# A graph layer and a gated delta-rule scan: who adds the two parts of the scan's output

## The chip, the cores and the metric

The kernel runs on one core of one Trainium2 chip. The metric is the device time of one execution in microseconds (us). The median of three runs of the kernel before is 1380.05 us (1379.79 to 1383.12).

## The reference

The input has 1250 rows of 512 values. A graph layer comes first: a normalisation, a message for each of 41250 edges, a sum of the messages by destination, and a gated update. Then comes a second normalisation and a layer with a recurrent state. It projects each row to queries, keys, values and gates for 8 heads of 64, routes each row to 2 of 4 experts, and keeps one 64x64 state S for each pair of expert and head:

```
def step(S, x):
    qt, kt, vt, bt, gt = x
    S = S * jnp.exp(gt)[..., None, None]
    kv = jnp.einsum('bhk,ebhkv->ebhv', kt, S)
    delta = (vt[None] - kv) * bt[..., None]
    S = S + kt[None, :, :, :, None] * delta[..., None, :]
    ot = jnp.einsum('bhk,ebhkv->ebhv', qt * scale, S)
    return (S, ot)
```

The outputs of the experts are summed with the routing weights, normalised, gated, projected by Wo and added to the input.

## The kernel before, in words

All data is float32. The rows are padded to 1280 and the recurrence is computed in NC = 40 chunks of C = 32 rows. A stage ahead of the scan has prepared, for each chunk, the inverse of a 32x32 system per head and expert (X_scratch), the masked attention matrices (A_scratch), keys and values (KV_scratch), and the decay factors. The scan then walks the chunks in order. It is the part that the change touches.

The 8 heads are worked on in two halves, hh = 0 and hh = 1, of 4 heads x 4 experts. The state of one half is 128 x 512. Each engine has its own instruction stream, written by hand in a fixed order; semaphores are the only link between them. An engine executes its stream in order, so a wait blocks everything behind it. For chunk c the streams are:

- TensorE, `chunk` (L999): `from_state(c, 0)` (L941: keys and queries times the state), `add_to_state(c-1, 1)` (L972), `from_queries(c-1, 0)` (L982), `attend(c-1, 0)` (L995: attention times the solved values), `solve(c, 0)` (L958), then the same with the halves exchanged: `from_state(c, 1)`, `add_to_state(c, 0)`, `from_queries(c-1, 1)`, `attend(c-1, 1)`, `solve(c, 1)`.
- VectorE: `residual` (L1375, L1378), `new_state` of the other half (L1390) and `update` (L1384) for each half. `residual` needs the first product of `from_state`, and its second instruction needs the chunk's keys and values to have been loaded (`kv_in`). `solve` needs `residual`, `update` needs `solve`, `add_to_state` needs `update`, `new_state` needs `add_to_state` and the decayed state, and the next chunk's `from_state` needs `new_state`. This ring is the recurrence.
- ScalarE: `update_back` (L664), `output_ready` (L669), `queries_back` (L657, four small copies that scale the query product), `stage_next` (L643). `output_ready` of half 0 waits, by `o_st`, for the DMA that has stored the output of two chunks earlier.
- GpSimd: `sum_queries` (L471, L473: sums the query products of the four experts into `qsum`) and `decay_state` (L461: 128x512, the state times its decay). The decayed state is made nearly a chunk ahead of its use.
- SyncE issues every DMA of the scan. `store_output` (L377) waits for `o_ok0` and `o_ok1` of chunk c and then issues four DMAs (L382). Behind every second chunk's wait stand the loads for two chunks ahead of need: four of X_scratch (L354), one of KV_scratch (L359), four of A_scratch (L364). Loads and stores are in one queue, in the order of `four_chunks` (L386).

The output of a chunk is `qsum` (the part from the state before the chunk) plus the attention product (the part from within the chunk). Before, both are added in PSUM: `from_queries` multiplies `qsum` by an identity matrix (128x128, into 128x64) with `start=True`, and `attend` accumulates its products on it. `output_ready` copies the sum to `osb`, and SyncE stores that.

The decay factors of the first stages of the layer use the semaphores `lg_pre`, `p_ok`, `ab_pre` and `ab_ok`. After the scan, the rows are normalised and projected in ten tiles.

Of the kernel before, what the change touches and what calls it, by code (L numbers as in the profile page):

```python
# [42 lines left out]
X = 4  # L43
# [36 lines left out]
def build(nc, io):  # L80
    with ExitStack() as ctx:
# [113 lines left out]
        qtmp = take(wreg, 5632, 128)  # L195
        state4, sdec4 = (x.rearrange("p (s h e v) -> p s h e v", s=2, h=2, e=X) for x in (state, sdec))
# [15 lines left out]
        for k, name in enumerate(("a", "b", "ax", "eb", "y")):  # L212
# [16 lines left out]
            "sm_mm", "lg_pre", "p_ok", "ab_pre", "ab_ok", "gw_ok", "gw_in", "vg_mm", "v_ok", "v_st0", "v_st1", "gt_ok", "gn_ok",  # L229
# [177 lines left out]
        def _(pool):  # L407
# [66 lines left out]

            decay_state(0, 0)
# [4 lines left out]
            with pool.Fori(0, NC // 2 - 1) as i:  # L480
                for q in (1, 0):
                    c = i * 2 + (2 - q)
                    sum_queries(c, q, 0)
                    decay_state(c, 1)
                    sum_queries(c, q, 1)
                    decay_state(c + 1, 0)
            for hh in range(2):
                sum_queries(NC - 1, 1, hh)
# [3 lines left out]
        def _(act):  # L492
# [66 lines left out]
            def routing_exp():  # L559
# [3 lines left out]
                act.wait_ge(S["lg_pre"], 1)  # L563
                nc.scalar.activation(rt["p"], rt["lg"], ACT.Exp).then_inc(S["p_ok"], 1)
                act.wait_ge(S["ab_pre"], 2)
# [105 lines left out]
            def chunk(c, q, n, stored, more=True):  # L671
# [3 lines left out]
                if n >= 2:  # L675
                    output_ready(c - 2, q, 1)
                queries_back(c, q, 0)
# [7 lines left out]
                queries_back(c, q, 1)  # L685
# [4 lines left out]
            for c in range(4):  # L690
                chunk(c, c % 2, c, None if c < 3 else 64)
            with act.Fori(2, NC // 2 - 1) as i:
                for q in range(2):

                    chunk(i * 2 + q, q, 4, i * 64 + (64 * q - 64))
            for q in range(2):
                chunk(NC - 2 + q, q, 4, 32 * NC + (64 * q - 128), q == 0)
# [828 lines left out]
```

## Time and profile before

| What | us |
|---|---|
| median of three runs | 1380.05 |
| the profiled execution's own time | 1381.66 |
| its span in the profile | 1379.9 |
| PE (TensorE matmul) busy in the span | 1198.0 (87%) |
| DVE (VectorE) busy | 847.0 (61%) |
| POOL (GpSimd) busy | 527.1 (38%) |
| ACT (ScalarE) busy | 507.8 (37%) |

The profile is of one execution, taken by the hardware profiler. A row of the timeline gives the start in us from the span's start, the duration, the engine, the line of the kernel, the operation with the tensors that it writes and reads, and in square brackets the idle time of the engine before it with what ended it. PEld is TensorE's weight load, SPq is SyncE's queue, and a DMA row is the time in which its instruction was issued, not the transfer. A chain of waits is followed backwards from the last instruction: at each step to what released it. PEclk is the clock that TensorE was granted, as a share of its full speed. Matmuls overlap, so their durations add up to more than the time between their starts.

### The profile page before, as it was taken

How to read it: one execution, taken by the hardware profiler on the slowest of the kernel's cores; microseconds unless marked ns; L12 is line 12 of the kernel's file. 1: busy time of each engine (PE TensorE's matmuls, PEld its weight loads, DVE VectorE, ACT ScalarE, POOL GpSimd, SP SyncE). 2: the span in 40 equal slices, each digit the busy share in tenths (PEclk: the TensorE clock that was granted, in tenths of full speed). 3: DMA queues.
4: the chain of work that ended last, by engine and by line, in shares of the span. 5: the costliest groups of instructions: out<-in, count | busy, mean ns of one | idle time of the engine just before them, and what ended most of it. 6: DMA issues, size and time to landing. Idle time of an engine off the chain costs nothing. (4 is left out here: it accounts for less than half of the span.)

```text
span 1379.9 us, 26418 instructions
## 1 busy us (share of the span) xinstructions
PE 1198.0 (87%) x7862; PEld 561.3 (41%) x7862; DVE 847.0 (61%) x1500; ACT 507.8 (37%) x1211; POOL 527.1 (38%) x666
## 2 busy tenths in 40 slices
PE   6899999999999679999999995777970199999979
PEld 3333333333333234444444543444430066666644
DVE  4456666666566400555454484787999866666676
ACT  1154455555455301222122234554110055555531
POOL 1277777777777300000000000543221166666620
PEclk9999999999999889999999998777995599999999
DMA  5488888888888432000000223577113134444411
GB/s 184 152 256 261 266 261 255 259 271 257 254 276 261 133 165 89 34 0 0 1 0 31 91 53 53 117 171 175 39 49 103 76 59 86 80 81 81 80 32 67
DMA packets 214505, 178.08 MB, mean 129 GB/s; under 512 B 159935, under 2 KB 175551, under 8 KB 214434
## 3 DMA queue, kind: packets, MB, share of 16 engines
q1 hardware_dynamic: 187266, 90.38, 23.9%
q0 software_dynamic: 25920, 84.96, 19.8%
q10 hardware_dynamic: 1248, 1.91, 0.4%
q8 instruction: 31, 0.51, 0.2%
q14 instruction: 40, 0.33, 0.1%
HBM read 147.91 MB, written 26.64 MB: 127 GB/s over the span
## 5 line engine op out<-in xcount | busy, mean ns | idle before, releaser
L428 POOL DMA_INDIRECT arena<-P_scratch,arena x324 | 308.7, 953 | 112.1 <-issue 84.1
L758 PE MATMUL psum<-arena 128*128 128x512 f32 x648 | 309.5, 617 | 20.6 <-DVE arena L1128 14.0
L520 ACT ACTIVATE arena<-arena 128x512 f32<-128x512 f32 x324 | 201.9, 630 | 200.9 <-DVE arena L1128 196.6
L1128 DVE TENSOR_TENSOR arena<-psum,arena 128x512 f32<-128x512 f32 x324 | 215.3, 688 | 97.8 <-DMA arena<-P_scratch,arena 49.6
L758 PEld LDWEIGHTS psum<-arena 128*128 128x128 f32 x648 | 113.9, 191 | 218.7 <-DVE arena L1128 117.3
L434 POOL MEMSET accT<- 128x512 f32 x1 | 0.5, 524 | 296.9 <-DVE xt L1198 296.9
L941 PE MATMUL psum<-accT,arena 64*32 64x256 f32 x1280 | 54.4, 397 | 68.3 <-DVEq L1360 68.3
L827 PE MATMUL psum<-arena 128*128 128x512 f32 x240 | 108.0, 593 | 0.6 <-ACT arena L539 0.6
L832 PE MATMUL psum<-arena,hT 128*128 128x512 f32 x240 | 107.9, 593 | 0.0
L461 POOL TENSOR_TENSOR arena<-accT,arena 128x512 f32<-128x512 f32 x79 | 82.3, 1042 | 50.5 <-issue 50.5
L657 ACT ACTIVATE accT<-psum,arena 128x64 f32<-128x64 f32 x320 | 74.4, 321 | 51.7 <-PE psum L941 51.7
L771 PE MATMUL psum<-arena 128*32 128x512 f32 x648 | 87.2, 610 | 3.9 <-ACT arena L520 3.9
L849 PE MATMUL psum<-arena,hT 128*128 128x512 f32 x160 | 79.2, 614 | 1.5 <-ACT hT L546 1.5
L925 PE MATMUL psum<-arena,hT 128*128 128x512 f32 x160 | 70.6, 604 | 4.2 <-DVE arena L1308 4.2
L1384 DVE TENSOR_TENSOR arena<-psum,arena 128x256 f32<-128x256 f32 x80 | 34.0, 425 | 61.0 <-PE psum L958 61.0
L832 PEld LDWEIGHTS psum<-arena,hT 128*128 128x128 f32 x240 | 45.7, 190 | 57.3 <-issue 57.3
L471 POOL TENSOR_TENSOR arena<-accT 128x128 f32<-128x128 f32 x80 | 36.4, 455 | 82.9 <-ACT accT L657 82.9
L827 PEld LDWEIGHTS psum<-arena 128*128 128x128 f32 x240 | 45.0, 190 | 54.3 <-issue 53.0
L664 ACT ACTIVATE arena<-psum 128x256 f32<-128x256 f32 x80 | 30.6, 383 | 95.2 <-DVE arena L1384 95.2
L972 PE MATMUL psum<-arena 32*64 32x256 f32 x632 | 53.3, 401 | 12.3 <-DVE arena L1384 8.8
L443 POOL TENSOR_TENSOR arena<-arena,fixed 128x256 f32<-128x256 f32 x20 | 13.4, 668 | 126.8 <-issue 102.2
L1181 DVE TENSOR_TENSOR arena<-psum,accT 128x1024 f32<-128x1024 f32 x10 | 12.2, 1225 | 79.2 <-PE psum L832 79.2
(210 smaller groups left out, 1716.1 us busy)
## 6 DMA issues: line engine op xcount, KB each, us to landing
arena<-ea_T SPq DMA_DIRECT2D x27, 768.0 KB, 6.0
arena<-P_scratch,arena POOLq DMA_INDIRECT x324, 3.8
L_scratch<-arena SPq DMA_DIRECT2D x40, 128.0 KB, 2.3
A_scratch<-arena SPq DMA_DIRECT2D x40, 128.0 KB, 1.7
arena<-KV_scratch SPq DMA_DIRECT2D x20, 256.0 KB, 3.0
accT<-X_scratch SPq DMA_DIRECT2D x80, 64.0 KB, 2.1
accT<-A_scratch SPq DMA_DIRECT2D x80, 64.0 KB, 2.5
arena<-wih_T SPq DMA_DIRECT2D x1, 3072.0 KB
```

The source lines that it names most:

```text
L428: nc.gpsimd.indirect_dma_start(pg[:, k % PGN, :], None, P_dram, bass.IndirectOffsetOnAxis(ap=srci[:, k:k + 1], axis=0)).then_inc(landed[k ...
L461: nc.gpsimd.tensor_tensor(sdec4[:, :, hh], state4[:, :, hh], GamC[:, :, bass.ds(c, 1), hh * X:(hh + 1) * X].rearrange("p s c n -> p s (c n ...
L520: nc.scalar.activation(rl[:, k % RLN, :], pg[:, k % PGN, :], ACT.Relu).then_inc(S["relu_ok"], 1)
L657: ins = nc.scalar.activation(qss[q][:, g_ * 64:(g_ + 1) * 64], psum[:, 4 * hh + 1, e * 64:(e + 1) * 64], ACT.Copy, scale=wGam[:, bass.ds(c ...
L758: nc.tensor.matmul(psum[:, k % RB, :], ea[:, k // LAST % 2, (k % LAST) * TP:(k % LAST + 1) * TP], a["w1e"], start=True, stop=True).then_in ...
L771: nc.tensor.matmul(psum[W * j:W * j + W, 4, :], oh[:, b % 2, k - b * BODY, :], rl[:, k % RLN, :], start=(u % GT == 0), stop=(u == last), s ...
L827: m = nc.tensor.matmul(psum[0:TP, q + g_, :], aggT[:, k, rows_], wih[:, k, g_ * D:(g_ + 1) * D], start=(k == 0), stop=(g_ == 2 and k == KC ...
L832: m = nc.tensor.matmul(psum[0:TP, q + g_ + (g_ == 2), :], hT[:, k, rows_], whh[:, k, g_ * D:(g_ + 1) * D], start=(g_ == 2 and k == 0), sto ...
L849: m = nc.tensor.matmul(psum[:, RING[m_ % 4], :], hT_t, proj["wq" if q else "wk"][:, k, :], start=(k == 0), stop=(k == KC - 1))
L925: m = nc.tensor.matmul(psum[:, m_ % 4, :], hT[:, k, t * 128:(t + 1) * 128], proj["wg" if m_ % 2 else "wv"][:, k, :], start=(k == 0), stop= ...
L941: m = nc.tensor.matmul(psum[at_:at_ + 32, 4 * hh + w_, 0:256], kqs[q][64 * h2:64 * h2 + 64, 2 * hh + s_, w_, :], state[64 * h2:64 * h2 + 6 ...
L1128: nc.vector.tensor_tensor(pg[:, slot, :], psum[:, k % RB, :], pg[:, slot, :], ALU.add)\
```

## The change

`from_queries` and its matmul leave TensorE. `attend` starts its own accumulation, and waits for `o_raw`, the copy of the chunk before. ScalarE copies the attention product alone to a new buffer `oraw`. GpSimd has a new function `output`, which adds `oraw` and `qsum` and writes `osb`; it stands behind `decay_state` in GpSimd's stream, for the chunk before the current one. The wait for the store DMA moves from ScalarE to GpSimd. `queries_back` and the copy get waits that keep them from overwriting buffers still in use. To make room, the semaphores `lg_pre` and `p_ok` are merged into `ab_pre` and `ab_ok`. SyncE's stream is not edited.

```diff
@@ gpsimd
+            def output(c, q, hh, stored):
+
+                pool.wait_ge(S[f"o_raw{hh}"], c + 1)
+                pool.wait_ge(S["q_sum"], c * 4 + (2 * hh + 2))
+                if stored is not None:
+                    pool.wait_ge(S[f"o_st{q}"], stored)
+                pool.sem_inc(S["gather_go"], 1)
+                at_ = hh * 64
+                nc.gpsimd.tensor_tensor(osb[q][:, at_:at_ + 64], oraw[q][:, at_:at_ + 64], qsum[q][:, at_:at_ + 64], ALU.add)\
+                    .then_inc(S[f"o_ok{hh}"], 1)
+
+            def chunk(c, q, stored):
+                sum_queries(c, q, 0)
+                decay_state(c, 1)
+                output(c - 1, 1 - q, 0, stored)
+                sum_queries(c, q, 1)
+                decay_state(c + 1, 0)
+                output(c - 1, 1 - q, 1, None)
...
-            with pool.Fori(0, NC // 2 - 1) as i:
+            for c in range(1, 5):
+                chunk(c, c % 2, 64 * ((c - 1) // 2) or None)
+            with pool.Fori(2, NC // 2 - 1) as i:
                 for q in (1, 0):
-                    c = i * 2 + (2 - q)
-                    sum_queries(c, q, 0)
-                    decay_state(c, 1)
-                    sum_queries(c, q, 1)
-                    decay_state(c + 1, 0)
+                    chunk(i * 2 + (2 - q), q, i * 64)
...
@@ scalar
-            def queries_back(c, q, hh):
+            def queries_back(c, q, hh, n):
 
                 act.wait_ge(S[f"ks_mm{hh}"], c * 2 + 2)
+                if n >= 2:
+                    act.wait_ge(S["q_sum"], c * 4 + (2 * hh - 6))
...
-            def output_ready(c, q, hh):
+            def attention_back(c, q, hh, n):
 
                 act.wait_ge(S[f"o_mm{hh}"], c + 1)
-                nc.scalar.activation(osb[q][:, hh * 64:(hh + 1) * 64], psum[:, 4 * hh + 3, 0:64], ACT.Copy).then_inc(S[f"o_ok{hh}"], 1)
+                if n >= 2:
+                    act.wait_ge(S[f"o_ok{hh}"], c - 1)
+                nc.scalar.activation(oraw[q][:, hh * 64:(hh + 1) * 64], psum[:, 4 * hh + 3, 0:64], ACT.Copy).then_inc(S[f"o_raw{hh}"], 1)
...
-                    if stored is not None:
-                        act.wait_ge(S[f"o_st{1 - q}"], stored)
-                    output_ready(c - 1, 1 - q, 0)
+                    attention_back(c - 1, 1 - q, 0, n - 1)
...
@@ tensor
-            def from_queries(c, r, hh, first):
-
-                if not first:
-                    pe.wait_ge(S[f"o_ok{hh}"], c)
-                pe.wait_ge(S["q_sum"], c * 4 + (2 * hh + 2))
-                nc.tensor.matmul(psum[:, 4 * hh + 3, 0:64], ident[:, :], qsum[r % 2][:, hh * 64:hh * 64 + 64], start=True, stop=False,
-                                 skip_group_check=True)
-
-            def attend(c, r, i, hh):
+            def attend(c, r, i, hh, first):
 
                 if hh == 0:
                     pe.wait_ge(S[f"a_in{r // 2}"], i * 64 + 64)
+                if not first:
+                    pe.wait_ge(S[f"o_raw{hh}"], c)
                 pe.wait_ge(S[f"u_ok{hh}"], c + 1)
...
-                                             start=False, stop=(e == X - 1), skip_group_check=True)
+                                             start=(e == 0), stop=(e == X - 1), skip_group_check=True)
```

## Rows read from the trace of the kernel before

**Rows 1.** The chain of waits by line, from 1110 to 1328 us, shares of that stretch.

```profile
by line: PE psum L972 22.9%; PE psum L995 21.4%; PE psum L941 20.2%; PE psum L958 16.3%; PE psum L982 12.9%; issue 5.7%; DVE arena L1384 0.4%; ACT arena L664 0.2%; ACT arena L669 0.1%; DVEq L1384 0.1%
```

**Rows 2.** Busy time by stretch: bounds, length, PE, PEld, DVE, ACT, POOL, PEclk, DMA share, GB/s.

```profile
1178.50:1304.50 126.00, 118.71 (x2559) 75.92 (x2552) 82.84 (x177) 67.14 (x288) 78.03 (x132) 1.00 0.42 80
```

**Rows 3.** Timeline, TensorE's matmuls over one chunk.

```profile
1183.07 0.66 PE L941 MATMUL psum<-accT,arena 64*32 64x256 f32 x16
...
1183.82 0.66 PE L972 MATMUL psum<-arena 32*64 32x256 f32 x8
...
1184.41 0.43 PE L982 MATMUL psum<-arena,ident 128*128 128x64 f32 x2
...
1184.78 0.68 PE L995 MATMUL psum<-arena,accT 64*64 64x64 f32 x16
...
1185.29 0.63 PE L958 MATMUL psum<-arena,accT 64*64 64x64 f32 x16
...
1185.85 0.66 PE L941 MATMUL psum<-accT,arena 64*32 64x256 f32 x16
...
1188.80 0.66 PE L941 MATMUL psum<-accT,arena 64*32 64x256 f32 x16
```

**Rows 4.** Timeline, VectorE in the first half of that chunk.

```profile
1183.29 0.42 DVE L1384 TENSOR_TENSOR arena<-psum,arena 128x256 f32<-128x256 f32 x1 [0.85 <-PE psum L958]
...
1183.90 0.42 DVE L1375 TENSOR_TENSOR arena<-psum,arena 128x256 f32<-128x256 f32 x1 [0.18 <-PE psum L941]
...
1184.36 0.42 DVE L1378 TENSOR_TENSOR arena<-arena 128x256 f32<-128x256 f32 x1
...
1184.70 0.68 DVE L1390 TENSOR_TENSOR accT<-arena,psum 128x512 f32<-128x512 f32 x1
```

**Rows 5.** Timeline, ScalarE's copy and GpSimd in that chunk.

```profile
1185.14 0.46 POOL L471 TENSOR_TENSOR arena<-accT 128x128 f32<-128x128 f32 x1 [1.12 <-ACT accT L657]
...
1185.57 0.22 ACT L669 ACTIVATE arena<-psum 128x64 f32<-128x64 f32 x1 [0.20 <-PE psum L995]
1185.68 0.32 POOL L473 TENSOR_TENSOR arena<-arena 128x64 f32<-128x64 f32 x1
...
1185.95 1.04 POOL L461 TENSOR_TENSOR arena<-accT,arena 128x512 f32<-128x512 f32 x1
```

**Rows 6.** Timeline, SyncE's queue over two chunks.

```profile
1181.52 1.93 SPq L354 DMA_DIRECT2D accT<-X_scratch  x4
1183.65 0.36 SPq L359 DMA_DIRECT2D arena<-KV_scratch  x1
...
1186.28 6.38 SPq L382 DMA_DIRECT2D ht<-arena  x8
1192.94 1.94 SPq L354 DMA_DIRECT2D accT<-X_scratch  x4
```

**Rows 7.** SyncE's waits, 1109.5 to 1178 us, then 1178 to 1310: total, times, longest.

```profile
SPq L380 <- ACT arena L669: 4.1, 2, 3.7
...
SPq L380 <- ACT arena L669: 9.7, 12, 1.1
```

**Rows 8.** The last load of keys and values, its landing times (L359), and its user.

```profile
DMA to landing us min/median/max: 2.7/3.0/4.0
...
1309.67 0.36 SPq L359 DMA_DIRECT2D arena<-KV_scratch  x1
...
1316.12 0.42 DVE L1378 TENSOR_TENSOR arena<-arena 128x256 f32<-128x256 f32 x1
```

**Rows 9.** VectorE's L1378 beside GpSimd's L461: two places, and GpSimd's longest operation (L451).

```profile
1127.04 0.50 DVE L1378 TENSOR_TENSOR arena<-arena 128x256 f32<-128x256 f32 x1
...
1137.91 1.04 POOL L461 TENSOR_TENSOR arena<-accT,arena 128x512 f32<-128x512 f32 x1
...
1138.49 0.74 DVE L1378 TENSOR_TENSOR arena<-arena 128x256 f32<-128x256 f32 x1
...
L451 POOL TENSOR_TENSOR hT<-hT,fixed x10: 1337/1810/2340, 966.6 to 1028.4; 128x512 f32<-128x512 f32 x10
```

**Rows 10.** The end of the scan: ScalarE's copies, and TensorE's wait for them.

```profile
1327.25 0.42 ACT L669 ACTIVATE arena<-psum 128x64 f32<-128x64 f32 x2
1327.52 0.43 PE L982 MATMUL psum<-arena,ident 128*128 128x64 f32 x2 [0.19 <-ACT arena L669]
```

More of the change, by code:

```diff
@@ L195, in build @@
         qtmp = take(wreg, 5632, 128)
+        oraw = [take(wreg, 5760 + 128 * q, 128) for q in range(2)]
         state4, sdec4 = (x.rearrange("p (s h e v) -> p s h e v", s=2, h=2, e=X) for x in (state, sdec))
@@ L479, in _ @@
             decay_state(1, 0)
-            with pool.Fori(0, NC // 2 - 1) as i:
+            for c in range(1, 5):
+                chunk(c, c % 2, 64 * ((c - 1) // 2) or None)
+            with pool.Fori(2, NC // 2 - 1) as i:
                 for q in (1, 0):
-                    c = i * 2 + (2 - q)
-                    sum_queries(c, q, 0)
-                    decay_state(c, 1)
-                    sum_queries(c, q, 1)
-                    decay_state(c + 1, 0)
+                    chunk(i * 2 + (2 - q), q, i * 64)
+            sum_queries(NC - 1, 1, 0)
+            output(NC - 2, 0, 0, 64 * (NC // 2 - 1))
+            sum_queries(NC - 1, 1, 1)
+            output(NC - 2, 0, 1, None)
             for hh in range(2):
-                sum_queries(NC - 1, 1, hh)
+                output(NC - 1, 1, hh, 64 * (NC // 2 - 1))
         @block.scalar
@@ L664, in update_back, with chunk @@
                 nc.scalar.activation(usb[q][:, hh * 256:(hh + 1) * 256], psum[:, 4 * hh + 2, 0:256], ACT.Copy).then_inc(S[f"u_ok{hh}"], 1)
-            def output_ready(c, q, hh):
+            def attention_back(c, q, hh, n):
                 act.wait_ge(S[f"o_mm{hh}"], c + 1)
-                nc.scalar.activation(osb[q][:, hh * 64:(hh + 1) * 64], psum[:, 4 * hh + 3, 0:64], ACT.Copy).then_inc(S[f"o_ok{hh}"], 1)
-            def chunk(c, q, n, stored, more=True):
+                if n >= 2:
+                    act.wait_ge(S[f"o_ok{hh}"], c - 1)
+                nc.scalar.activation(oraw[q][:, hh * 64:(hh + 1) * 64], psum[:, 4 * hh + 3, 0:64], ACT.Copy).then_inc(S[f"o_raw{hh}"], 1)
+            def chunk(c, q, n, more=True):
                 if n >= 1:
@@ L690, in _ @@
             for c in range(4):
-                chunk(c, c % 2, c, None if c < 3 else 64)
+                chunk(c, c % 2, c)
             with act.Fori(2, NC // 2 - 1) as i:
                 for q in range(2):
-                    chunk(i * 2 + q, q, 4, i * 64 + (64 * q - 64))
+                    chunk(i * 2 + q, q, 4)
             for q in range(2):
-                chunk(NC - 2 + q, q, 4, 32 * NC + (64 * q - 128), q == 0)
+                chunk(NC - 2 + q, q, 4, q == 0)
             update_back(NC - 1, 1, 1)
-            output_ready(NC - 2, 0, 1)
-            act.wait_ge(S["o_st1"], 64 * (NC // 2 - 1))
+            attention_back(NC - 2, 0, 1, 4)
             for hh in range(2):
-                output_ready(NC - 1, 1, hh)
+                attention_back(NC - 1, 1, hh, 4)
             def core_back(t):
@@ L1005, in chunk @@
                     add_to_state(b, rb, ib, 1)
-                    from_queries(b, rb, 0, b0)
-                    attend(b, rb, ib, 0)
+                    attend(b, rb, ib, 0, b0)
                 solve(c, r, i, 0, not before)
@@ L1011, in chunk @@
                 if before:
-                    from_queries(b, rb, 1, b0)
-                    attend(b, rb, ib, 1)
+                    attend(b, rb, ib, 1, b0)
                 solve(c, r, i, 1, not before)
@@ L1021, in _ @@
             for hh in range(2):
-                from_queries(NC - 1, 3, hh, False)
-                attend(NC - 1, 3, NC // 4 - 1, hh)
+                attend(NC - 1, 3, NC // 4 - 1, hh, False)
             def core_T(t):
@@ L1222, in routing @@
                 st.then(nc.vector.tensor_reduce(rt["mx"], sm[:, :, 16:20], AX.X, ALU.max))
-                nc.vector.tensor_tensor(rt["lg"], sm[:, :, 16:20], over(rt["mx"][:, :, None], TT, X), ALU.subtract).then_inc(S["lg_pre"], 1)
+                nc.vector.tensor_tensor(rt["lg"], sm[:, :, 16:20], over(rt["mx"][:, :, None], TT, X), ALU.subtract).then_inc(S["ab_pre"], 1)
                 st.then(nc.vector.tensor_tensor(rt["a"], sm[:, :, 0:8], over(f["dtb"][:, None, :], TT, H), ALU.add))
```

20 lines of the change are left out of this document (10 added, 10 removed).

## The prediction, made before the changed kernel ran

> **What bounds the kernel now.** I read the busy table first, to find the scan: from about 1096 to 1328 us, 40 chunks, some 232 us of the 1379.9. Nothing outside it is edited but two merged semaphores. Then the chain of waits over the scan [rows 1]: TensorE's lines hold nearly all of it, and the line that the change removes, L982, holds 12.9%. The table by stretch [rows 2] says that TensorE is busy 118.7 of 126 us there at a granted clock of 1.00 (2.4 GHz), ScalarE 67, GpSimd 78, VectorE 83. So three engines have room and TensorE has none. The timeline of a chunk [rows 3] gives the pitch: `from_state(c, 0)` starts at 1183.07 and its successor at 1188.80, 5.73 us a chunk. So far this is a TensorE bound. One view speaks against stopping here: SyncE's queue [rows 6]. From the first L354 at 1181.52 to the next at 1192.94 are 11.42 us, and nine loads and eight stores fill almost all of it; the stores alone take 6.38 us with one wait inside. That queue waits only 9.7 us in 132 us, twelve times [rows 7], so it is 93% full, fuller than TensorE's rival engines, though no busy table lists it.
>
> **The change part by part.**
>
> Removed from TensorE: 80 pairs of L982 (two passes each). From L982's start to L995's start are 1184.78 - 1184.41 = 0.37 us [rows 3], and all of it lies on the chain. 80 x 0.37 = 29.6 us, 0.74 a chunk. If nothing else bound, the pitch would be 5.73 - 0.74 = 4.99 us. What is late next?
>
> The recurrence. `solve` starts at 1185.29 and L1378, which it needs, ends at 1184.78 [rows 3, 4]: 0.51 us. A hand-over from VectorE to TensorE takes about 0.11 (L1384 ends at 1183.71, L972 starts at 1183.82). After a shift by 0.37 there is 0.14, enough. L1390 ends at 1185.38 and `from_state` of the other half starts at 1185.85: 0.47, after the shift 0.10, just enough. I charge nothing for these two, with up to 0.1 a chunk as the upper bound (4 us in all); a speed-up by them is excluded, since nothing in the ring is shortened but TensorE's part.
>
> ScalarE: the copy stays as it is, 128x64 from PSUM in 0.22 us [rows 5]; two waits are added a chunk and one is dropped. It is idle for 47% of the stretch [rows 2]. It writes `qsum`'s inputs sooner, not later. Cost 0. If that cover were gone, an extra wait would sit ahead of L657; it is done before 1185.14 [rows 5], and TensorE wants it for the L972 behind the L941 of 1185.85 [rows 3], 1.3 us later at the least. `attend` now waits for the copy of a chunk earlier (`o_raw`); that copy stands a whole chunk ahead. Cost 0.
>
> GpSimd: 80 adds of 128x64, never seen with these operands. L473 has the same shape and takes 0.32 us, L461, 128x512, takes 1.04 [rows 5], the same shape beside VectorE up to 2.34 [rows 9]. I take 0.32. GpSimd's work for one half runs from 1185.14 to 1186.99, 1.85 us, so it becomes 2.2, with some 0.1 for three waits that are read while L461 still runs. Two halves make 4.4 to 4.6 of a pitch of 4.99 or more: it fits. The decay made until 1186.99 is wanted by the L1390 one chunk after that of 1184.70 [rows 4], at 1190.4: 3.4 us ahead, so a late add is absorbed too. The wait for the store DMA now sits in GpSimd's queue, ahead of the next `sum_queries` and `decay_state`, with that same 3.4 us of cover.
>
> The store. SyncE waits for `o_ok1`, which now comes from GpSimd. The copy that gave it is followed by a hand-over (0.11) and the add (0.32), so the same event is answered 0.4 us later. That matters only where SyncE is idle, and it is about to be idle nowhere.
>
> SyncE: its stream is not edited, and nothing in it becomes shorter. Over 132 us from 1178 it waited 9.7 us, of 11.5 pairs of chunks: 122.3 / 11.5 = 10.6 us of issuing a pair (10.7 with the loops' own steps), 5.35 a chunk. TensorE would do a pair in 9.98. So TensorE outruns the queue that feeds it. This is the step that I put first: the queue becomes the bound.
>
> What the queue delivers last is what counts. The load of keys and values, L359, is issued 2.1 us after its L354 group and lands 3.0 us after that [rows 6, 8]; L1378 of the chunk needs it. The last of these loads is issued at 1309.67, lands at 1312.67, and is used at 1316.12 (chunk 38): 3.45 us of slack [rows 8]. After the change SyncE no longer waits for outputs once it has begun. Its first wait, 3.7 us [rows 7], ends at 1109.7 and stays, for chunk 0 is not faster in any way that matters. Up to the last load it waits 4.1 - 3.7 + 9.7 = 10.1 us in 13 places; as passing a wait takes time too, I take 9.5 of it (an estimate: 0.05 each stays). The last load is then issued at 1300.2 and L1378 runs at 1303.2 and not at 1316.12: 12.9 us gained. (TensorE by itself would have gained 37 chunks x 0.74 = 27 us by there, so the queue decides.)
>
> From there to the end no load is waited for: six L982 pairs remain, five at 0.37 and the last, which waited for a copy anyway [rows 10], at 0.3: 2.1 us. The tiles after the scan are untouched.
>
> Sum: 9.5 + 3.4 + 2.1 = 15.0 us. The profiled execution took 1381.66 us for a span of 1379.9; it becomes 1366.6. That is 1.6 above the median of the runs shown; from the median 1380.05 the forecast is 1365.0.
>
> **A rule weighed against the trace.** The row: L1378 takes 0.42 us, but 0.50 and 0.74 in the two places where it starts 0.22 and 0.46 us before GpSimd's L461 ends [rows 9]; it is the one VectorE instruction of the scan with both inputs in SBUF. Elsewhere it starts 0.06 to 0.13 us after L461 has ended, and the new add is put exactly there. If L1378 has to sit out the add and the rest of L461, it is stretched by up to 0.45 us in the half that has 0.19 to spare and by 0.3 in the one that has none: 4.99 + 0.26 + 0.3 = 5.55 us a chunk, 0.18 under today's, 7 us gained in 40 chunks: 1373. The Trainium skill, SBUF — State Buffer, section "SBUF: two separate sides", says that VectorE and GpSimd share one port pair by a lock held for a whole instruction, and that a VectorE operation with two SBUF inputs is shut out while a GpSimd operation reads SBUF. By that rule the trace agrees in direction; the stretch in it is 0.14 us less than the overlap. The add is short and often queues behind L1378 and not ahead of it, so I keep it as a rival.
>
> **The rivals.**
>
> A, the queue does not bind, or its issues shrink when they are not interleaved with waits: TensorE alone, 29.6 us gained, 1350.5. For it: [rows 1]. Against it: the issuing time in [rows 6], which is instruction after instruction. Chance 0.12.
>
> B, the shared reads above bind: 1373, with 1369 to 1377 by how often the add goes first. It needs 5.36 or more a chunk to show at all. Chance 0.17.
>
> C, GpSimd becomes the bound, on the other side. Its half is 1.85 us plus x; today's half is 2.86. It decides the pitch, and makes the kernel slower, from x = 1.0. The nearest row for x is 0.32, but the 128x512 add beside VectorE had 1.8 in the middle and 2.34 at most [rows 9]. With x = 1.2 a chunk takes 6.1 us and the kernel 15 us more: 1395. Chance 0.05.
>
> D, the matmuls go but the ring takes all of it back (for instance `attend` waiting for `o_raw` through a late GpSimd): 1380. Chance 0.05.
>
> **How the numbers follow.** The forecast, the queue as the bound, has 0.61. Its own range is 1361 to 1369 (2.7 or 4.0 us for a landing, 0.1 a chunk for the ring). The range that leaves out A and C reaches over B: 1355 to 1377. A measurement here tells 0.3%, about 4 us, from no change, so faster means under 1376. Faster: the forecast, A, and most of B, 0.89. Within 0.3%: D and a rest of B, 0.06. Slower: C, 0.05.
>
> **What would show it.** No L982 rows; TensorE's pitch near 5.36 a chunk and uneven: two chunks near 5.0 and then a stop in which L1378 waits for a DMA of KV_scratch, every second chunk. SyncE's waits at L380 gone between 1110 and 1290. GpSimd's add at 0.32 us, GpSimd idle before L471 still, but only some 0.2 to 0.5 us. If instead L1378's mean rises to 0.6 or more and `solve` follows it closely with no DMA wait, B is right. A pitch of 5.0 with SyncE still waiting shows A. The forecast is wrong if the L354 groups stand further apart than 10.7 us, or if GpSimd stops for `o_st` longer than its 3.4 us of cover.

## The result, and the profile after

The changed kernel takes 1368.65 us, median of 4 runs (1367.4 to 1369.88), beside 1380.82 (1379.79 to 1383.12) for the kernel before on the same chip: a ratio of 0.991, 95% interval 0.9892 to 0.9927, 12.2 us less. The forecast was 1365.0 with a range of 1355 to 1377. The profiled execution took 1369.33 us for a span of 1367.5; that of before 1381.66 for 1379.9. So 12.3 us of gain stand against the 15.0 of the sum. TensorE's busy time fell by 19.1 us, from 1198.0 to 1178.9. Outside the scan little changed: its first `from_state` starts 0.6 us later than before, at 1096.58 and not at 1095.96, and behind the last load the kernel gains what the forecast gave it there, within 0.2 us.

In the changed kernel the lines are: `from_state` L964, `solve` L981, `add_to_state` L995, `attend` L1012; VectorE's residual L1389 and L1392 (before L1375 and L1378), its update L1398, `new_state` L1404; ScalarE's copies L681, L688 and, new, L695; GpSimd's decay L462, its query sums L472 and L474, and the new add L484; SyncE's wait for the output L381, its stores L383, the loads L355 (inverses), L360 (keys and values) and L365 (attention).

First the busy time of a stretch of the scan that needs no start and no end (bounds, length, PE, PEld, DVE, ACT, POOL, PEclk, DMA share, GB/s), of the changed kernel; it answers to [rows 2] (126 us there):

```profile
1178.50:1290.00 111.50, 103.13 (x2356) 63.39 (x2352) 84.26 (x168) 65.88 (x276) 89.52 (x169) 1.00 0.44 83
```

TensorE is busy 92% of it, against 94% before. An engine whose lines were cut by an eighth, and which is hardly less busy, looks like the bound still. But the busy time of matmuls reaches into the gaps between them, and VectorE, whose instructions are the same, is busy 84.26 of 111.5: 4.0 us of a chunk of 5.29, where it was 3.77 of 5.73. Something stretches them. The queue of SyncE tells more. Its timeline over two chunks of the changed kernel, with the next load group of inverses behind, answers to [rows 6]:

```profile
1183.13 1.93 SPq L355 DMA_DIRECT2D accT<-X_scratch  x4
1185.26 0.36 SPq L360 DMA_DIRECT2D arena<-KV_scratch  x1
1185.72 1.98 SPq L365 DMA_DIRECT2D accT<-A_scratch  x4
1187.89 5.33 SPq L383 DMA_DIRECT2D ht<-arena  x8
1193.51 1.93 SPq L355 DMA_DIRECT2D accT<-X_scratch  x4
```

10.38 us here, 10.64 on the mean of the last 13 pairs, where before 11.42 lay between two groups. Seventeen transfers are issued in it, one behind the other. SyncE's waits from 1109.5 to 1310 us are one line in the changed kernel (in total, times, longest), where [rows 7] had two:

```profile
SPq L381 <- POOL arena L484: 6.0, 2, 5.8
```

Both of its waits lie at the start; from 1178 on there is none, where the kernel before waited 9.7 us in 12 places. And now others wait for what the queue brings late. The waits in the changed kernel from 1178 to 1290 us (us in total, times, longest):

```profile
POOL arena L472 <- ACT accT L681: 10.2, 24, 0.7
POOL arena L484 <- DMA ht<-arena: 8.3, 11, 1.0
...
DVE arena L1392 <- DMA arena<-KV_scratch: 2.3, 5, 0.7
```

The first of them is GpSimd's idle time, 39.6 us in the same stretch of the kernel before. The last is what the forecast had asked for: VectorE waits for the load of keys and values. The timeline of a little more than one chunk of the changed kernel shows that wait, the new add, and one more thing:

```profile
1230.88 0.32 POOL L484 TENSOR_TENSOR arena<-arena 128x64 f32<-128x64 f32 x1
1231.07 0.42 DVE L1392 TENSOR_TENSOR arena<-arena 128x256 f32<-128x256 f32 x1 [0.38 <-DMA arena<-KV_scratch]
...
1234.51 0.32 POOL L484 TENSOR_TENSOR arena<-arena 128x64 f32<-128x64 f32 x1 [0.93 <-DMA ht<-arena]
...
1235.59 1.04 POOL L462 TENSOR_TENSOR arena<-accT,arena 128x512 f32<-128x512 f32 x1
...
1236.06 0.86 DVE L1392 TENSOR_TENSOR arena<-arena 128x256 f32<-128x256 f32 x1
...
1236.59 0.50 POOL L484 TENSOR_TENSOR arena<-arena 128x64 f32<-128x64 f32 x1
```

L1392 waits 0.38 us for its load, the add takes the forecast's 0.32, and it stands 0.93 us in GpSimd's queue for a store to land, with the query sum and the decay behind it. In the next chunk L1392 takes 0.86 us instead of 0.42, since it begins beside the decay L462, which is late behind the store's wait. Over 1150 to 1290 us the view of that one line (ns: least, median, most) is, in the kernel before and then in the changed one:

```profile
L1378 DVE TENSOR_TENSOR arena<-arena x49: 424/425/426, 1150.0 to 1287.5; 128x256 f32<-128x256 f32 x49
```

```profile
L1392 DVE TENSOR_TENSOR arena<-arena x54: 424/524/1071, 1149.8 to 1289.3; 128x256 f32<-128x256 f32 x54
```

The end of the queue, in the changed kernel: the last load of keys and values, and its user in chunk 38 ([rows 8] before, at 1309.67 and 1316.12):

```profile
1300.20 1.94 SPq L355 DMA_DIRECT2D accT<-X_scratch  x4
1302.34 0.36 SPq L360 DMA_DIRECT2D arena<-KV_scratch  x1
...
1305.62 0.46 DVE L1392 TENSOR_TENSOR arena<-arena 128x256 f32<-128x256 f32 x1
```

L1392 of chunk 38 comes 10.5 us sooner, not 12.9. The last place to look is the start of the scan. TensorE's timeline in the changed kernel has three stops there that the kernel before doesn't have ([idle before <- releaser]):

```profile
1120.45 0.39 PE L1012 MATMUL psum<-arena,accT 64*64 64x64 f32 x6 [2.17 <-issue]
...
1133.89 0.39 PE L981 MATMUL psum<-arena,accT 64*64 64x64 f32 x6 [1.07 <-issue]
...
1141.01 0.66 PE L964 MATMUL psum<-accT,arena 64*32 64x256 f32 x13 [1.01 <-issue]
```

Each lies inside a line, 6 or 13 matmuls ahead of its end, where no semaphore is waited for, and "issue" says that the trace knows of nothing that TensorE waited for. The table by stretch of the changed kernel shows what the first of them does beside:

```profile
1118.00:1120.40 2.40, 0.28 (x9) 0.14 (x5) 0.79 (x2) 0.25 (x2) 2.13 (x4) 1.00 0.57 127
1120.40:1125.00 4.60, 4.55 (x87) 3.18 (x95) 2.07 (x4) 1.95 (x8) 1.78 (x4) 0.65 0.26 49
```

TensorE is busy 0.28 of 2.4 us, and in the 4.6 us behind it the granted clock is 0.65, a mixture of its two levels 2.4 and 1.2 GHz; in the kernel before it is 1.00 in the same stretch. So a stop of 2.2 us costs more than itself. (The clock ahead of the stop, from 1109 to 1118 us, was 1.00.)

### The profile page after: what moved, and what is told of

Read it like the earlier page. It is cut to its first block and busy times, and to the rows that moved or that the text cites. A ratio compares the mean times of both kernels' runs of the same rounds, so it can differ in the third digit from the quotient of the medians.

```text
span 1367.5 us, 26357 instructions
## 1 busy us (share of the span) xinstructions
PE 1178.9 (86%) x7702; PEld 544.0 (40%) x7702; DVE 855.3 (63%) x1500; ACT 509.0 (37%) x1211; POOL 557.6 (41%) x746
## 5 line engine op out<-in xcount | busy, mean ns | idle before, releaser
L964 PE MATMUL psum<-accT,arena 64*32 64x256 f32 x1280 | 55.9, 397 | 69.5 <-DVEq L1374 68.3
L462 POOL TENSOR_TENSOR arena<-accT,arena 128x512 f32<-128x512 f32 x79 | 82.3, 1042 | 50.5 <-issue 50.4
L681 ACT ACTIVATE accT<-psum,arena 128x64 f32<-128x64 f32 x320 | 74.2, 315 | 56.2 <-PE psum L964 53.8
L688 ACT ACTIVATE arena<-psum 128x256 f32<-128x256 f32 x80 | 30.7, 383 | 88.0 <-DVE arena L1398 88.0
L995 PE MATMUL psum<-arena 32*64 32x256 f32 x632 | 53.4, 405 | 9.9 <-DVE arena L1398 7.0
L1195 DVE TENSOR_TENSOR arena<-psum,accT 128x1024 f32<-128x1024 f32 x10 | 12.2, 1225 | 79.3 <-PE psum L855 79.3
L1162 DVE TENSOR_TENSOR accT<-accT,psum 128x160 f32 x56 | 18.0, 322 | 68.0 <-PE psum L805 62.0
L981 PE MATMUL psum<-arena,accT 64*64 64x64 f32 x1280 | 54.9, 224 | 5.8 <-issue 5.0
```

The costliest lines, as they stand in the source:

```text
L462: nc.gpsimd.tensor_tensor(sdec4[:, :, hh], state4[:, :, hh], GamC[:, :, bass.ds(c, 1), hh * X:(hh + 1) * X].rearrange("p s c n -> p s (c n ...
L964: m = nc.tensor.matmul(psum[at_:at_ + 32, 4 * hh + w_, 0:256], kqs[q][64 * h2:64 * h2 + 64, 2 * hh + s_, w_, :], state[64 * h2:64 * h2 + 6 ...
L981: m = nc.tensor.matmul(psum[rows_, 4 * hh + 2, e * 64:(e + 1) * 64], xbd[r // 2][rows_, r % 2, g_, :], resid[rows_, g_ * 64:(g_ + 1) * 64] ...
L995: m = nc.tensor.matmul(psum[64 * h2:64 * h2 + 64, 4 * hh + s_, 256:512], kvg[r // 2][rows_, r % 2, hh * 64:hh * 64 + 64], ups[rows_, hh * ...
```

## The experiments

A pitch below is taken from start to start of the residual's L1392 of half 0 in the timeline; "steady" is the mean from chunk 10 to chunk 38 (28 chunks), "start" the six chunks from 2 to 8. Before: steady 5.73 (1155.72 to 1316.12), start 34.5 us. Changed: steady 5.29 (1157.46 to 1305.62), start 36.9. Each was timed in three rounds against the kernel before on the same chip.

**1. Half of the stores, in the changed kernel.** Is SyncE's queue the bound? Half of the output is then not stored. The counts for which others wait on the stores are halved with it.

```diff
-                for h in range(4):
+                for h in range(2):
                     sp.dma_start(core[32 * r:32 * r + 32, ...
...
```

> The changed kernel with two of the four output stores of each chunk left out (half of the output is not stored, so the result is incomplete). SyncE then issues some 2.6 us less per pair of chunks. Theory Q, SyncE's queue bounds the changed kernel's scan: its pair falls from 10.64 us to about 8.0, below what the ring of engines needs (5.05 to 5.15 us a chunk in the undisturbed chunks, 10.2 a pair), so the scan falls to 10.2 a pair, 36 chunks x 0.22 = 8 us, and the stops at its start (7.3 and 6.5 us for chunks 3 and 4) shrink by some 3 more: 1357. Theory P, GpSimd's added work or the shared reads of VectorE and GpSimd bound it: nothing moves, 1368.

Measured: 1362.63 us (1359.81 to 1365.7), ratio 0.9868 (0.9838 to 0.9897). The steady pitch is 5.10, the start 37.5. SyncE's waits from 1150 to 1290 us in this run:

```profile
SPq L381 <- POOL arena L484: 32.7, 14, 2.5
```

The queue is relieved and the kernel gets faster by 6 us, so the queue was the bound of the steady part. But it gets neither to the 4.99 of the forecast's ring nor to the time that theory gave it: 0.11 a chunk are missing, and the start did not get shorter at all. These two are what the rest looks for.

**2. The same in the kernel before.** TensorE should be its bound, and then it changes nothing. The edit is that of 1.

> The kernel before with the same two of four stores left out. Theory Q says that TensorE bounds it at 5.73 us a chunk and SyncE has 0.8 us to spare a pair: no change, 1380, at most 1 us less. If SyncE's queue was already part of the bound, it gets faster by more than 3 us.

Measured: 1381.69 us (1379.84 to 1385.23), ratio 1.0001 (0.9986 to 1.0016), steady pitch 5.73, unchanged. From 1150 to 1290 us this run has

```profile
SPq L380 <- ACT arena L669: 43.3, 12, 3.8
```

In the same stretch the kernel before waits 8.6 us in 11 places. So some 35 us of queue were freed, and not one was worth anything. The change moved the bound from TensorE to SyncE.

**3. The removal alone.** TensorE's L982 goes, and nothing comes for it: no copy aside, no add on GpSimd. The output lacks the part from the queries and the state. The wait for the store stays on ScalarE, as in the kernel before.

```diff
-                    from_queries(b, rb, 0, b0)
...
-                    from_queries(b, rb, 1, b0)
...
-                             start=False, stop=(e == X - 1)
+                             start=(e == 0), stop=(e == X - 1)
```

> The removal alone: TensorE's matmul of the query sum goes, ScalarE copies the attention product straight to the output buffer as before, GpSimd does not add (the query part is missing from the output). Theory Q: SyncE's queue bounds as in the changed kernel, 1366 to 1368; the add costs at most 1 or 2 us, at the start of the scan where the first store waits for it. Theory P: the add or its waits cost the rest, and the time falls to 1351 to 1356.

Measured: 1369.11 us (1368.05 to 1373.29), ratio 0.9916 (0.9888 to 0.9944), steady 5.34. So the add and its place in GpSimd's queue cost nothing that can be measured as long as the queue sets the pace. The wait for a late store is not gone here, it only stands elsewhere. ScalarE's waits from 1150 to 1290 us have

```profile
ACT arena L671 <- DMA ht<-arena: 18.1, 13, 1.6
```

and its residual line says more (ns: least, median, most):

```profile
L1371 DVE TENSOR_TENSOR arena<-arena x53: 424/507/1178, 1151.3 to 1289.9; 128x256 f32<-128x256 f32 x53
```

It is stretched here too, without any new work on GpSimd. So what puts the decay beside it is not the add. Two things are left that differ from the kernel before: VectorE follows a faster TensorE, and once a pair of chunks a late store holds up the engine that waits for it, with GpSimd's sum and decay behind. With half of the stores, where nothing waits for a store, the line is still stretched (0.54 in the median, 0.68 at most), so the first is enough for that much; the longest, over 1 us, are not there.

**4. The attention loads on ScalarE.** A way to relieve the queue that leaves nothing out.

```diff
                     if more and r % 2 == 1:
...
-                        sp.wait_ge(S["o_mm1"], c + 1)
-                        load_attention(g + 2, q)
```

and on ScalarE, behind the second and fourth of each four chunks, the same four transfers.

> The changed kernel with its whole result: the four loads of A_scratch per pair of chunks (2.2 us of issuing) move from SyncE's queue to ScalarE's, behind the second queries_back of every second chunk, where ScalarE waits 0.6 to 1.2 us for VectorE anyway. Theory Q: SyncE's pair becomes 8.5 us and the ring of 10.2 us a pair bounds, 1358, or 1362 if ScalarE's 2.1 us of issuing delay update_back into TensorE's path. Theory P: no gain, and slower than 1368 by what ScalarE loses.

Measured: 1367.38 us (1366.19 to 1369.84), ratio 0.9901 (0.9877 to 0.9926): a miss of 5 us or more. SyncE waits 26.5 us in it from 1150 to 1290, so it is relieved; the timeline of ScalarE shows what took its place:

```profile
1205.77 1.87 ACTq L711 DMA_DIRECT2D accT<-A_scratch  x3
1208.08 0.39 ACT L686 ACTIVATE arena<-psum 128x256 f32<-128x256 f32 x1 [2.42 <-issue]
```

ScalarE issues four transfers in a row, and the copy that TensorE's next `attend` needs stands behind them for 2.4 us. But the two chunks over which this wait reaches take 5.07 and 5.00 us, and TensorE waits for ScalarE no more than 0.2 us at a time (1.4 in six places). The steady pitch of 5.25 is a mean of chunks of 5.0 to 5.1 and of eight of 5.7 to 5.8. In such a one the residual's second instruction, L1401 here, begins just behind GpSimd's decay L460, and TensorE's `solve` L990 waits for it (second fence: from 1150 to 1290 us, in total, times, longest):

```profile
1214.98 1.04 POOL L460 TENSOR_TENSOR arena<-accT,arena 128x512 f32<-128x512 f32 x1
1215.03 1.27 DVE L1401 TENSOR_TENSOR arena<-arena 128x256 f32<-128x256 f32 x1
```

```profile
PE psum L990 <- DVE arena L1401: 3.2, 6, 0.5
```

So the gain was lost in stretched residuals. GpSimd waits 1.17 and 0.54 us for the late copies at 1208.83 and 1209.69, which may be what moved its decay; that was not tried.

**5 and 6. Idle matmuls ahead of the scan.** What are the three stops? Their places, counted in instructions of TensorE from the start of the scan (weight loads, matmuls and those that its queue runs itself), are 808, 1320 and 1576: 512 and 256 apart. The trace shows seven transfers of the instruction queue from 1100 to 1150 us of the changed kernel:

```profile
q8 instruction: 7, 0.11, 0.9%
```

0.11 MB by seven are 16 KB each (the kernel before has the same row, seven transfers and 0.11 MB). By the Trainium skill, Perfetto Trace Analysis, section "The 4-stage abstract model", an instruction has 64 bytes, and 16384 / 64 is 256: the trace's spacing agrees. If the stops are waits for code, they move against the lines when instructions are put ahead.

```diff
             pe.wait_ge(S["at_ok"], NC + 2)
+            for _ in range(32):
+                nc.tensor.matmul(psum[0:64, 7, 0:32], hT[:, 0, 0:64], proj["wv"][:, 0, 0:32], ...
...
```

The second kernel has `range(64)`.

> The changed kernel with 32 idle matmuls of TensorE (128 more weight-load and matmul instructions) put ahead of the product for v and the gate, where TensorE has 68 us to spare before the scan. In the changed kernel TensorE stands still for 2.17 us inside a line at its instruction 808 of the scan, and for 1.0 at 1320 and 1576; these lie 256 and 512 instructions apart, and a transfer of the instruction queue lies beside each. Theory F (TensorE's code of the not yet executed chunks arrives in blocks of 256 instructions and too late): the stops come 128 instructions earlier in the scan, near 680, 1192 and 1448, that is in other lines, as long as before within 0.7 us each. Theory G (they are caused by the data: loads of the scan, or waits in these lines): they stay at the same lines and chunks. The time is 1368.6 under both, 1.5 more or less with where a stop falls.

> As the kernel with 32 idle matmuls, but with 64 of them: 256 instructions, one whole block. Theory F: the stops lie again at 808, 1320 and 1576 of the scan, within a few instructions, as in the changed kernel without them. Theory G: same place in all three kernels. A third theory H (the stops depend on how much code lies between the last refill and the scan, in time): they move with neither rule. Time 1368.6, 1 us more or less.

Measured, 32 matmuls (128 instructions): 1370.21 us (1364.52 to 1373.01), ratio 0.9913 (0.9882 to 0.9945). TensorE's timeline, the lines L1015 (`attend`) and L984 (`solve`) being L1012 and L981 of the changed kernel:

```profile
1115.16 0.56 PE L1015 MATMUL psum<-arena,accT 64*64 64x64 f32 x12 [1.61 <-issue]
...
1128.24 0.56 PE L984 MATMUL psum<-arena,accT 64*64 64x64 f32 x11 [0.75 <-issue]
...
1135.90 0.27 PE L984 MATMUL psum<-arena,accT 64*64 64x64 f32 x1 [1.88 <-issue]
```

The stops are at instructions 680, 1192 and 1448: each 128 sooner, in other places of the lines. Two are as long as before within the 0.7 us expected; the third is 0.87 longer, 1.88 instead of 1.01. With 64 matmuls (256 instructions) the time is 1368.38 us (1365.77 to 1369.76), ratio 0.9904 (0.9885 to 0.9922). TensorE's timeline:

```profile
1113.08 0.42 PE L998 MATMUL psum<-arena 32*64 32x256 f32 x1 [1.35 <-issue]
...
1125.68 0.68 PE L984 MATMUL psum<-arena,accT 64*64 64x64 f32 x16 [0.36 <-issue]
...
1132.38 0.39 PE L984 MATMUL psum<-arena,accT 64*64 64x64 f32 x6 [1.14 <-issue]
...
1139.23 0.66 PE L967 MATMUL psum<-accT,arena 64*32 64x256 f32 x13 [0.73 <-issue]
```

The places are 552, 1064, 1320 and 1576: the grid of the changed kernel again, with `solve` x6 and `from_state` x13 as there, while the first stop is not at 808, as theory F had it, but one block sooner, at 552. Theory G (data or waits) falls. The stops are waits for TensorE's own code, at the limits of blocks of 256 instructions, in the four unrolled chunks and the first pass of the loop behind them. Behind 1150 us no kernel here has a stop inside a line. Which block is late, and by how much, varies from kernel to kernel.

**7. One load on ScalarE instead of four.** The load of keys and values only, one transfer for two chunks, behind the copy L695 of the even chunk.

```diff
-                        sp.wait_ge(S["su_mm1"], c + 1)
-                        load_keys_values(g + 2, q)
...
                     attention_back(c - 1, 1 - q, 0, n - 1)
+                if load is not None:
+                    load_keys_values(c, *load)
                 update_back(c, q, 0)
...
```

On ScalarE the function waits for `su_mm1` and issues with `act.dma_start`.

> The changed kernel, whole result, with the one load of keys and values of each two chunks (L360, 19 of them) issued by ScalarE behind the copy of L695 of the even chunk, instead of by SyncE. SyncE's queue then has 16 transfers for two chunks instead of 17. Theory Q (SyncE's queue is the bound of the steady part, 10.64 us for two chunks, and the ring alone would take 10.2): one issue less takes 0.53 to 0.67 off, to 10.0 to 10.1, below the ring, so the pair is 10.2 to 10.3 and the time about 18 x 0.4 = 7 less, 1361.5 (1360 to 1364). Theory A (ScalarE can't take an issue without handing it on to TensorE, as four at once did): a pair of 10.4 to 10.7 and 1366 to 1369.

Measured: 1362.19 us (1359.76 to 1364.05), ratio 0.9862 (0.9843 to 0.9881), steady pitch 5.07, 10.15 for two chunks. It does all the work of the kernel and beats both, the changed one by 6.5 us. Its queues, over one pair:

```profile
1200.01 1.93 SPq L355 DMA_DIRECT2D accT<-X_scratch  x4
1202.13 1.93 SPq L365 DMA_DIRECT2D accT<-A_scratch  x4
1204.26 5.32 SPq L383 DMA_DIRECT2D ht<-arena  x8
...
1207.09 0.34 ACTq L713 DMA_DIRECT2D arena<-KV_scratch  x1
...
1209.86 1.95 SPq L355 DMA_DIRECT2D accT<-X_scratch  x4
```

Sixteen issues by SyncE, 9.85 us here, and one by ScalarE of 0.34; the next copy on ScalarE starts 0.46 us behind it and waited for VectorE, not for the issue. Taking one transfer in seventeen off the queue is worth as much as taking away four stores in seventeen transfers (1): from there on something else is the bound.

**8. Half of the decay, with half of the stores.** What keeps the ring at 5.10? Beside half of the stores, the decay of half of the state is left out.

```diff
-                nc.gpsimd.tensor_tensor(sdec4[:, :, hh], state4[:, :, hh],
+                nc.gpsimd.tensor_tensor(sdec4[:, 0:1, hh], state4[:, 0:1, hh],
...
```

> The changed kernel with two of the four stores of a chunk, and with GpSimd's decay L462 over half of its state (half of the decay is left out). With the stores halved alone the time was 1362.6 and the pitch 5.10 where the predicted ring was 4.99. Theory S (the decay beside L1392 stretches it from 0.40 to 0.86 in one half of each chunk, and so makes the ring longer): with a decay of 0.54 instead of 1.04 it falls less often beside L1392, whose mean duration goes from 0.51 to 0.43 to 0.46, and the pitch to 5.00 to 5.03, the time to 1359 to 1360. Theory R (the 5.10 lie in TensorE's own part): the mean duration of L1392 falls too, but the pitch stays 5.08 to 5.12 and the time at 1362.6.

Measured: 1360.75 us (1359.57 to 1361.37), ratio 0.9848 (0.9831 to 0.9864), 1.9 less than with the stores alone. The steady pitch is 5.02, alternating 4.99 and 5.04, and the residual's line

```profile
L1392 DVE TENSOR_TENSOR arena<-arena x56: 424/426/566, 1151.8 to 1289.7; 128x256 f32<-128x256 f32 x56
```

has its old median again, 0.43 where 1 had 0.54. Theory S holds: the stretch of L1392 beside GpSimd is the 0.08 between 5.10 and 5.02. With it gone the ring is within 0.03 of the forecast's 4.99.

**9. One issue more.** Issuing, or bytes? The last of a chunk's four stores becomes two of half its rows.

```diff
-                for h in range(4):
+                for h, lo, n in ((0, 0, 32), (1, 0, 32), (2, 0, 32), (3, 0, 16), (3, 16, 16)):
...
```

> The changed kernel with the last of a chunk's four stores split into two of half its rows: 10 stores for two chunks instead of 8, the same bytes. Theory Q (the bound is the time that SyncE takes to issue one transfer after the other, whatever it carries): two issues more at 0.63 (10.64 us by 17) to 0.67 each make the pair 11.9 to 12.0, 18 to 19 pairs 23 to 25 more, 1391 to 1394. Theory D (the bound is what the transfers take on the DMA engines): the same bytes take the same time, the pair stays at 10.6 to 10.8 and the time at 1368 to 1371.

Measured: 1391.99 us (1389.35 to 1395.23), ratio 1.0072 (1.0045 to 1.0098): slower than the kernel before, by one more transfer a chunk that carries no byte more. The steady pitch is 6.00, 12.0 for two chunks. The timeline of its queue:

```profile
1204.07 1.93 SPq L355 DMA_DIRECT2D accT<-X_scratch  x4
...
1208.97 7.07 SPq L383 DMA_DIRECT2D ht<-arena  x10
1216.33 1.93 SPq L355 DMA_DIRECT2D accT<-X_scratch  x4
```

Ten stores take 6.67 or 7.07 us, eight took 5.33 or 5.83: 0.6 to 0.7 us for each issue. VectorE's line says where it arrives (waits, 1150 to 1290 us):

```profile
DVE arena L1392 <- DMA arena<-KV_scratch: 15.4, 11, 2.8
```

**10 to 12. The decay ahead of the adds.** If the decay beside L1392 costs 0.08 a chunk, put it elsewhere. The first kernel has this edit alone, the second the load of 7 as well, the third also one of the four attention loads on ScalarE, in the other chunk.

```diff
             def chunk(c, q, stored):
-                sum_queries(c, q, 0)
                 decay_state(c, 1)
+                sum_queries(c, q, 0)
                 output(c - 1, 1 - q, 0, stored)
-                sum_queries(c, q, 1)
                 decay_state(c + 1, 0)
+                sum_queries(c, q, 1)
                 output(c - 1, 1 - q, 1, None)
```

> The changed kernel, whole result, with GpSimd's order changed: in each half of a chunk the decay L462 comes ahead of the two adds L472 and L474 instead of behind them, and starts when its half of the state is written. It then lies beside L1398 and L1389, which read PSUM, and ends before L1392 starts. Theory S: L1392 is stretched no more, its mean falls from 0.54 to 0.44 or less. Theory Q with it: SyncE's queue is the bound, so the shorter ring is worth nothing here: the pair stays at 10.6 and the time at 1367 to 1369. Rival: the ring is the bound after all, then the pair is 10.1 to 10.3 and the time 1360 to 1363.

> Both edits together, whole result: the load of keys and values of each two chunks issued by ScalarE, and GpSimd's decay ahead of its adds. With the load moved alone the time was 1362.2 and a pair took 10.15 us with SyncE waiting for nothing that the trace shows. If the ring is what the pair waits for, it falls to 2 x 5.02 = 10.04, the pitch of the run with half of the decay, and the time by 18 x 0.11 = 2 to 1360 (1358.5 to 1361.5). If SyncE's 16 issues are still the bound, at 0.63 each 10.1, the pair stays at 10.1 and the time at 1361 to 1363.

> The kernel with both edits, and one of the four loads of the attention matrices of each two chunks issued by ScalarE as well, in the other chunk, behind the copy L695 of the odd half: 15 issues for SyncE, two single ones for ScalarE. Theory: SyncE then has 15 x 0.63 = 9.5 us in a pair of 10.04, so it waits for about 0.5 of a pair; the pair is 10.0 to 10.05 and the time at or 1 us below that of the kernel with one load moved, 1359 to 1360.5. Rival: a second issue of ScalarE reaches TensorE's copies as four at once did, a chunk with it takes 0.1 to 0.3 more, and the time is 1361 to 1364.

Measured: the order alone 1368.37 us (1365.31 to 1369.48), ratio 0.9907 (0.989 to 0.9923), the time of the changed kernel. With the load of 7 moved as well 1367.24 (1366.42 to 1367.98), ratio 0.9895 (0.9878 to 0.9911): some 5 us *more* than 7, where 2 less were expected. With a second load moved 1367.1 (1365.86 to 1367.61), ratio 0.9892 (0.9875 to 0.9909). Both of the last two have a steady pitch of 5.22. The timeline of the second kernel tells why, GpSimd's sums being L470 and L472 there, the residual L1398:

```profile
1201.92 0.45 POOL L470 TENSOR_TENSOR arena<-accT 128x128 f32<-128x128 f32 x1
1202.06 0.59 DVE L1398 TENSOR_TENSOR arena<-arena 128x256 f32<-128x256 f32 x1
...
1202.45 0.38 POOL L472 TENSOR_TENSOR arena<-arena 128x64 f32<-128x64 f32 x1
```

and its residual's line over 1150 to 1290 us:

```profile
L1398 DVE TENSOR_TENSOR arena<-arena x54: 521/579/620, 1149.9 to 1288.2; 128x256 f32<-128x256 f32 x54
```

The decay has left the residual alone, and the adds have taken its place, in both halves of every chunk: the least duration is 0.52, no residual is free any more. In the kernel of 7 the decay met it in some halves only, and its line was

```profile
L1398 DVE TENSOR_TENSOR arena<-arena x56: 424/468/687, 1150.3 to 1289.7; 128x256 f32<-128x256 f32 x56
```

0.11 us more in the median, twice a chunk, are 0.22, and the pitch rose by 0.15. My picture was that only the long decay mattered; adds of 0.32 to 0.46 us do as well. The first of the three also misled: its time came out as expected, but not for the reason given. Its residual got no shorter (median 0.60), so it does not tell whether a shorter ring would have been worth nothing under the queue. The third adds that with the ring at 5.22 a fifteenth or sixteenth issue of SyncE is no matter: 1367.1 and 1367.24 are the same.

## Why the prediction was right, and where its sum was off

*TensorE stops being the bound, and SyncE's queue becomes it.* Right, and shown from both sides: 2 (no gain from a free queue before), 1 and 7 (6 us from a freer queue after), 9 (one more issue a chunk makes the steady pitch 0.71 longer and the kernel 23 us, inside the range expected). The 29.6 us of TensorE's time were worth 12.

*The add, the copy and the waits cost nothing.* Right as long as the queue binds: 3 against the changed kernel, 1369.11 and 1368.65. ScalarE got four more waits a chunk for the one dropped, not two as the forecast counted, which made no difference that shows. The add took 0.32 us as [rows 5] had it for the same shape, and 0.50 and more beside L1392. GpSimd did stand for a store to land, 8.3 us in 11 places, 1.0 at most, and the cover of 3.4 us held for the `new_state` that wants the decay. The forecast looked no further: the late decay also falls beside L1392, as here:

```profile
1255.85 0.32 POOL L484 TENSOR_TENSOR arena<-arena 128x64 f32<-128x64 f32 x1 [0.99 <-DMA ht<-arena]
...
1257.19 1.07 DVE L1392 TENSOR_TENSOR arena<-arena 128x256 f32<-128x256 f32 x1
```

The decay L462 starts in between, at 1256.93.

*The queue's term, 9.5 us.* This is the term that was mis-sized: the last L355 group came 7.3 us sooner (1307.53 before, 1300.20 after). Piece by piece, against the forecast's 10.88 a pair (17 pairs from 1113.13 to 1298.0): the first load group was issued 1.04 us later (1114.17), 0.6 of it because the scan began later; the first four pairs took 47.65 us to 1161.82 instead of 43.5, 4.15 more; the last 13 took 10.64 each, 3.0 less in all. Together 2.2 less gain. The first four groups, 11.9 us apart on the mean, are past the 10.7 that the forecast itself had named as a sign of being wrong; the last 13 keep within it on the mean. I had taken the queue as the only limit from the first load on. It was not: in the first eight chunks TensorE waits for its own code, 2.17 + 1.07 + 1.01 us, and runs at a lower granted clock behind the first stop. That these stops are code is shown (5, 6). That the start's loss is not the queue's is shown too: with half of the stores the six chunks of the start take 37.5 us against 30.6 at its own pitch of 5.10. That the stops account for all of it was not tried, since no kernel here got rid of them.

*The slack of the last load, 3.4 us, and the six pairs at the end, 2.1.* Measured 3.2 (10.5 less 7.3) and 1.9 (12.4 of span less 10.5). Right within 0.2 each.

*The ring at 4.99.* Nearly: 5.02 when little stretches L1392 (8: 0.57 at most), 5.10 as it is (1). The forecast charged up to 0.1 a chunk and took none. In the changed kernel it costs little by itself, as the queue is above it. It shows as soon as the queue is relieved.

*Rival B, the shared reads.* The stretch it foresaw came, 0.86 us at 1236.06 where L462 ends at 1236.63, and up to 1.07. By the row L1392 had 0.29 us left beyond the decay's end for work of 0.42, so it lost 0.44 of an overlap of 0.57. The Trainium skill, SBUF — State Buffer, section "SBUF: two separate sides", has the loser of that port shut out for the other's whole instruction; by that L1392 would have ended 0.13 us later, and the rows decide: 0.14 less than the overlap, as in [rows 9] and in all 51 places of the changed kernel's scan where L1392 begins more than 0.15 us ahead of the end of a GpSimd instruction. The price was off: B needed 0.56 a chunk, and the runs show 0.08 for the decay (8) and 0.15 more where the adds meet it in both halves (11). The distance was read from one half alone: before, L1378 starts 0.06 to 0.13 us behind the decay's end in one half of a chunk and 0.34 in the other. And its cause was off: the stretch comes without the add as well (3). Rivals A, C and D fall by 1, by the 0.32 and by the result.

*What would show it.* The wait of L1392 for KV_scratch came, in 5 places of 1178 to 1290 and not at every second chunk. The last of these is at 1231.07. From there to 1290 the queue still sets the pace, as SyncE waits for nothing, but it reaches the ring another way: once a pair GpSimd stands 0.6 to 1.0 us for a store, and 1.3 to 1.7 us behind that L1392 begins beside the late decay and takes 0.69 to 1.07 us (1236.06, 1246.69, 1257.19, 1268.03, 1278.50, 1289.27).

## What to carry to other kernels

Before cutting work off the busiest engine, read how full the queues are that feed it: a SyncE queue with 17 issues per 10.6 us was in no busy table and kept back 6 us, and moving one issue of seventeen to an idle engine gave them back, half as much again as the change itself. Move issues one at a time, each to a place where nothing urgent stands behind it: one cost nothing here, while four in a row delayed ScalarE's next copy by 2.4 us and the kernel gained 1 us. When the bound is a ring through VectorE, look at which GpSimd instructions lie beside those of its instructions that read only SBUF, and change the order only with the timeline of the new phase in hand, since short adds in each half cost more than a long decay in some. A wait that an engine's cover seems to absorb still moves everything behind it, and can put it beside the wrong neighbour.

## What the runs showed of the hardware

TensorE's code arrives while the kernel runs, in transfers of 16 KB or 256 instructions. In straight code at the start of the scan it came 0.2 to 2.4 us late at the limits of such blocks, in every kernel whose TensorE had lost L982; the kernel before shows none, and the kernel of 2 two of 0.3 to 0.4. Why the slower TensorE escapes them was not tried and stays open. A stop of 2.2 us was followed by 4.6 us at a mean granted clock of 0.65. A store holds SyncE for 0.53 us, and 0.6 to 0.7 us lie from one issue to the next; half the rows take no less (9). And a VectorE instruction of 0.42 us with both inputs in SBUF takes up to 1.07 beside a GpSimd decay in the changed kernel (1.27 in 4) and 0.52 to 0.62 beside GpSimd's short adds (11). Where it begins second, it takes longer by the overlap less 0.14 us, beside decay and add alike: in the changed kernel's scan for overlaps of 0.15 to 0.79 us, in 11 for 0.22 to 0.35. Where it begins first, GpSimd's instruction is the longer one (0.50 for an add of 0.32). The ones with an input in PSUM (L1389, L1398) keep their 0.42 beside the same decay.
